# A graph kernel's second edge pass: the edge term is copied into the gather's slots by ScalarE, and the gather accumulates onto it

**Trace summary.** One profiled execution on the slowest core, in us unless ns is written; L12 is line 12 of the kernel. 1 busy time (PEld: TensorE's weight loads), 2 busy tenths in 40 slices (PEclk: granted clock), 3 DMA queues, 4 the chain that ended last, 5 costly groups with the idle time before them and its releaser, 6 DMA issues.

```text
span 2679.6 us, 42801 instructions
## 1 busy us (share of the span) xinstructions
PE 1791.4 (67%) x10667; PEld 1622.0 (61%) x10669; DVE 1181.6 (44%) x1642; ACT 894.9 (33%) x2327; POOL 1682.9 (63%) x1730
## 2 busy tenths in 40 slices
PE   0466666666666666658877777767777767407998
PEld 0466666666666566654766666666666666307996
DVE  6511111111111111114665565565565555598995
ACT  1444444444444444435111111110110111107885
POOL 3677777777777777752777777777777777301000
PEclk9666655555655655669655655565565666558999
DMA  3322222222222222212565665656656656417882
GB/s 78 94 72 74 73 74 73 72 75 78 72 74 73 73 72 76 74 44 83 167 170 165 174 172 163 172 165 170 172 167 171 171 162 172 133 36 244 256 258 96
DMA packets 310730, 332.39 MB, mean 124 GB/s; under 512 B 50899, under 2 KB 254972, under 8 KB 310714
## 3 DMA queue, kind: packets, MB, share of 16 engines
q0 software_dynamic: 67456, 165.54, 22.9%
q1 hardware_dynamic: 132682, 110.42, 14.0%
q10 hardware_dynamic: 110576, 56.24, 7.0%
HBM read 253.88 MB, written 79.36 MB: 124 GB/s over the span
## 4 chain that ended last, share of the span: by engine, by line
POOL 56%; issue 24%; PE 11%; DVE 5%; DMA 2%; ACT 2%; POOLq 0%; SPq 0%; DVEq 0%; ACTq 0%
POOL arena L599 28%; POOL arena L588 27%; PE acc L1362 7%; DVE arena L644 1%; DVE arena L918 1%; PE acc L1270 1%; DVE arena L877 1%; DMA arena<-h_d,arena 1%; PE acc L1389 0%; ACT arena L1013 0%; POOL arena L577 0%; POOL arena L613 0%; DVE arena L901 0%; DVE arena L910 0%; PE acc L1269 0%
## 5 line engine op out<-in xcount | busy, mean ns | idle before, releaser
L588 POOL DMA_INDIRECT arena<-h_d,arena x832 | 844.4, 1015 | 288.8 <-issue 264.8
L599 POOL DMA_INDIRECT arena<-kv_d,arena x832 | 800.8, 962 | 315.3 <-issue 253.0
L1228 PE MATMUL acc<-arena 128*128 128x128 f32 x1664 | 386.3, 426 | 230.8 <-ACT arena L1013 230.4
L1320 PE MATMUL acc<-we_s,arena 32*128 32x128 f32 x1664 | 377.8, 413 | 224.1 <-DVE arena L858 223.6
L1228 PEld LDWEIGHTS acc<-arena 128*128 128x128 f32 x1664 | 358.9, 327 | 237.4 <-issue 236.0
L1320 PEld LDWEIGHTS acc<-we_s,arena 32*128 32x128 f32 x1664 | 345.8, 311 | 249.0 <-DVE arena L858 247.1
L1013 ACT ACTIVATE arena<-arena 128x128 f32<-128x128 f32 x832 | 254.2, 387 | 591.9 <-DMA arena<-h_d,arena 591.6
L858 DVE TENSOR_TENSOR arena<-arena,acc 128x1024 f32<-128x1024 f32 x208 | 244.7, 1217 | 417.8 <-issue 315.9
L750 DVE COPY arena<-src_e 128x8 int32 (+1 forms) x104 | 18.3, 176 | 917.0 <-ACT arena L1013 917.0
L1108 ACT ACTIVATE arena<-acc 128x512 bf16<-128x512 bf16 x208 | 112.9, 594 | 917.5 <-issue 466.1
L1225 PEld LDWEIGHTS acc<-ones,arena 128*128 128x128 f32 x1664 | 307.3, 284 | 39.2 <-issue 39.2
(11 more groups left out here) (240 smaller groups left out, 1350.2 us busy)
## 6 DMA issues: line engine op xcount, KB each, us to landing
v_d<-arena ACTq DMA_DIRECT2D x104, 512.0 KB
arena<-v_d SPq DMA_DIRECT2D x104, 512.0 KB, 4.4
arena<-h_d,arena POOLq DMA_INDIRECT x832
arena<-kv_d,arena POOLq DMA_INDIRECT x832
arena<-attr_d SPq DMA_DIRECT2D x832, 16.0 KB
arena<-in_edge_attr SPq DMA_DIRECT2D x100, 128.0 KB, 2.5
attr_d<-arena SPq DMA_DIRECT2D x100, 128.0 KB
kv_d<-arena SPq DMA_DIRECT2D x6, 512.0 KB, 2.9
```

Source lines behind the costliest of these rows:

```text
L588: pool.indirect_dma_start(out=h_src[:, k, m, :], out_offset=None, in_=h_d, in_offset=bass.IndirectOffsetOnAxis(ap=src_ring[:, k, m:m + 1], ...
L599: pool.indirect_dma_start(out=kv_src[:, k, m, :, :].rearrange("p t f -> p (t f)"), out_offset=None, in_=kv_d, in_offset=bass.IndirectOffse ...
L1228: ins = T_.matmul(acc[:, bass.ds(b * P, P)], hot0[:, k, m, :], h_wgt[:, k, m, :], start=False, stop=True, skip_group_check=True)
L1320: ins = T_.matmul(bank(4 + j)[:, m * F:(m + 1) * F], attr_g[:, k, HALF * j + m, :], we_s[:, :], start=True, stop=True)
```

**Timings so far.**

| what | value |
|---|---|
| time, median of 3 | 2693.16 us (2684.97 to 2693.74) |
| span of the profiled execution | 2679.6 us |
| GpSimd busy | 1682.9 us, 63% of the span |
| TensorE busy (matmul) | 1791.4 us, 67% |
| VectorE busy | 1181.6 us, 44% |
| ScalarE busy | 894.9 us, 33% |
| DMA, mean rate | 124 GB/s |
| mean granted TensorE clock | 0.643 |
| second edge pass, first to last gather | 1251.8 to 2304.9 us |

**Reference program.**

```python
# 3,125 nodes of 128 features, 103,125 edges sorted by dst, 32 attributes an edge
h = jnp.maximum(_layernorm(x), 0.0)
x = x + _L0_gnn_ref(h, edge_index, edge_weight, ...)      # first edge pass
h = jnp.maximum(_layernorm(x), 0.0)
x = x + _L1_gnn_ref(h, edge_index, edge_attr, ...)        # second edge pass and the rest:

q = (x @ Wq + bq).reshape(n, 4, 32)
k = (x @ Wk + bk).reshape(n, 4, 32)
v = (x @ Wv + bv).reshape(n, 4, 32)
e = (edge_attr @ We).reshape(-1, 4, 32)
kj = k[src] + e
vj = v[src] + e
alpha = jnp.einsum('ehc,ehc->eh', q[dst], kj) / np.sqrt(32)
# softmax of alpha over the edges of each dst, then the weighted sum of vj, and dense layers
```

**Modification.** Two groups ahead of the gather, TensorE writes the edge term of a group into one of two pairs of PSUM banks (4 and 5, 6 and 7), and ScalarE copies it into both halves (k and v) of the group's slot in `kv_src`. The gather waits for this copy and adds the rows that it fetches onto the slot. VectorE's addition and the buffer `kv_edge` are gone: the product and the store read `kv_src`. ScalarE waits for the gather before it issues the store, and SyncE's attribute loads wait for TensorE's edge product.

```diff
 # GpSimd
                     pool.wait_ge(s_src1[k], i + 1)
+                    for j in range(2):
+                        pool.wait_ge(s_ekv[j], 4 * i + k + 1)
                     for m in range(G):
                         pool.indirect_dma_start(out=kv_src[:, k, m, :, :]..., in_=kv_d,
-                                                in_offset=...).then_inc(s_gath1[k], 16)
+                                                in_offset=...,
+                                                compute_op=ALU.add).then_inc(s_gath1[k], 16)
 # VectorE
-                    dve.wait_ge(s_vout[p], 16 + 16 * (2 * i + k // 2))
                     dve.wait_ge(s_gath1[k], 16 * G * i + 16 * G)
-                    for j in range(2):
-                        dve.wait_ge(s_edge[j], g_ + 1)
-                        V_.tensor_tensor(kv_edge[:, p, parts[j], :, :], kv_src[:, k, parts[j], :, :],
-                                         bank(4 + j)....to_broadcast([P, HALF, 2, F]), ALU.add).then_inc(s_kve[j], 1)
                     for j in range(2):
-                        V_.tensor_tensor(prod[:, j, :]..., kv_edge[:, p, parts[j], 0, :],
+                        V_.tensor_tensor(prod[:, j, :]..., kv_src[:, k, parts[j], 0, :],
                                          bank(2 + j)..., ALU.mult).then_inc(s_prod[j], 1)
 # ScalarE
+            def edges_of(g, k):
+                act.wait_ge(s_vout[k % 2], 8 * (g - k % 2))
+                for j in range(2):
+                    act.wait_ge(s_edge[j], 2 + g + 1)
+                    act.wait_ge(s_prod[j], g + 1)
+                    S_.activation(kv_src[:, k, HALF * j:HALF * (j + 1), :, :],
+                                  bank(4 + 2 * (k % 2) + j)....to_broadcast([P, HALF, 2, F]),
+                                  ACT.Copy).then_inc(s_ekv[j], 1)
+            def visits_of(g, k, landed, ahead):
+                if ahead:
+                    edges_of(g + EMBED, (k + EMBED) % 4)        # EMBED = 2
+                ...                                             # the one-hot copies, as before
+                act.wait_ge(s_gath1[k], landed)
+                act.dma_start(v_d[bass.ds(g, 1)]..., kv_src[:, k, :, 1, :]).then_inc(s_vout[k % 2], 16)
-                    act.wait_ge(s_kve[1], 2 + 2 * i + k + 1)
-                    act.dma_start(v_d[bass.ds(2 * i + k, 1)]..., kv_edge[:, k, :, 1, :]).then_inc(s_vout[k], 16)
 # TensorE, for group g: transposes as before, then
-                        pe.wait_ge(s_kve[j], 2 + g_)
-                        ... T_.matmul(bank(4 + j)[...], attr_g[...], we_s, ...)   # group g
+                embed(g + EMBED, k, ...)      # pe.wait_ge(s_ekv[j], g - 1); into bank(4 + 2 * k + j)
 # SyncE
-                    sp.wait_ge(s_kve[1], 1 + 2 * i + k)
+                    sp.wait_ge(s_edge[1], 1 + 2 * i + k)
```

More of the change, by code:

```diff
@@ L57, in gnn_kernel @@
     CHUNK = P // H
+    EMBED = 2
     NCH = V // CHUNK
@@ L191, in gnn_kernel @@
         kv_src = carve(4 * G * 2 * F).rearrange("p (k s t f) -> p k s t f", k=4, s=G, t=2)
-        kv_edge = carve(2 * G * 2 * F).rearrange("p (k s t f) -> p k s t f", k=2, s=G, t=2)
+        carve(2 * G * 2 * F)
         prod = carve(2 * HALF * F).rearrange("p (j n) -> p j n", j=2)
@@ L291, in gnn_kernel @@
         s_edge = sems("s_edge", 2)
-        s_kve = sems("s_kve", 2)
+        s_ekv = sems("s_ekv", 2)
         s_q = sems("s_q", 2)
@@ L599, in _ @@
                         pool.indirect_dma_start(out=kv_src[:, k, m, :, :].rearrange("p t f -> p (t f)"), out_offset=None, in_=kv_d,
-                                                in_offset=bass.IndirectOffsetOnAxis(ap=src_ring1[:, k, m:m + 1], axis=0)).then_inc(s_gath1[k], 16)
-            pool.wait_ge(s_score, NG)
+                                                in_offset=bass.IndirectOffsetOnAxis(ap=src_ring1[:, k, m:m + 1], axis=0),
+                                                compute_op=ALU.add).then_inc(s_gath1[k], 16)
+            pool.wait_ge(s_score, 1 + NG)
             for k in range(2):
@@ L619, in _ @@
             for k in range(2):
-                dve.sem_inc(s_kve[k], 2)
-            for k in range(2):
-                dve.sem_inc(s_prod[k], 1)
+                dve.sem_inc(s_prod[k], 4)
+            dve.sem_inc(s_score, 1)
             for k in range(4):
@@ L850, in _ @@
                 for k in range(4):
-                    g_, p = 4 * i + k, k % 2
+                    g_ = 4 * i + k
                     hot_of(g_ + 1, k + 1)
-                    dve.wait_ge(s_vout[p], 16 + 16 * (2 * i + k // 2))
                     dve.wait_ge(s_gath1[k], 16 * G * i + 16 * G)
+                    dve.wait_ge(s_score, 1 + g_)
                     parts = [slice(HALF * j, HALF * (j + 1)) for j in range(2)]
                     for j in range(2):
-                        dve.wait_ge(s_edge[j], g_ + 1)
-                        V_.tensor_tensor(kv_edge[:, p, parts[j], :, :], kv_src[:, k, parts[j], :, :],
-                                         bank(4 + j).rearrange("p (s f) -> p s f", s=HALF).unsqueeze(2).to_broadcast([P, HALF, 2, F]),
-                                         ALU.add).then_inc(s_kve[j], 1)
-                    for j in range(2):
-                        dve.wait_ge(s_kve[j], 2 + g_ + 1)
                         dve.wait_ge(s_q[j], g_ + 1)
-                        V_.tensor_tensor(prod[:, j, :].rearrange("p (s f) -> p s f", s=HALF), kv_edge[:, p, parts[j], 0, :],
+                        V_.tensor_tensor(prod[:, j, :].rearrange("p (s f) -> p s f", s=HALF), kv_src[:, k, parts[j], 0, :],
                                          bank(2 + j).rearrange("p (s f) -> p s f", s=HALF), ALU.mult).then_inc(s_prod[j], 1)
@@ L867, in _ @@
                     for j in range(2):
-                        dve.wait_ge(s_prod[j], 1 + g_ + 1)
+                        dve.wait_ge(s_prod[j], 4 + g_ + 1)
                         red = V_.tensor_reduce(score[:, bass.ds(G * g_ + HALF * j, HALF), :],
@@ L1102, in _ @@
             table_done(act)
[L1103 to L1109, removed]
-                    act.wait_ge(s_kve[1], 2 + 2 * i + k + 1)
-                    act.sem_inc(s_hop_act, 1)
-                    act.dma_start(v_d[bass.ds(2 * i + k, 1)].rearrange("g p s f -> p (g s) f"), kv_edge[:, k, :, 1, :]).then_inc(s_vout[k], 16)
@@ L1115, in _ @@
-            act.wait_ge(s_score, NG)
+            def edges_of(g, k):
[3 more added lines that the diff above has]
+                    act.wait_ge(s_prod[j], g + 1)
+                    act.sem_inc(s_hop_act, 1)
+                    S_.activation(kv_src[:, k, HALF * j:HALF * (j + 1), :, :],
+                                  bank(4 + 2 * (k % 2) + j).rearrange("p (s f) -> p s f", s=HALF).unsqueeze(2).to_broadcast([P, HALF, 2, F]),
+                                  ACT.Copy).then_inc(s_ekv[j], 1)
@@ new lines, in visits_of @@
+            def visits_of(g, k, landed, ahead):
+                if ahead:
+                    edges_of(g + EMBED, (k + EMBED) % 4)
+                for j in range(2):
+                    act.wait_ge(s_hott[j], g + 1)
+                    act.sem_inc(s_hop_act, 1)
+                    S_.activation(hot_t[:, k % 2, HALF * j:HALF * (j + 1), :],
+                                  bank(j).bitcast(bf16)[:, 0:HALF * P].rearrange("p (s e) -> p s e", s=HALF), ACT.Copy).then_inc(s_hotc[j], 1)
+                act.wait_ge(s_gath1[k], landed)
+                act.sem_inc(s_hop_act, 1)
+                act.dma_start(v_d[bass.ds(g, 1)].rearrange("g p s f -> p (g s) f"), kv_src[:, k, :, 1, :]).then_inc(s_vout[k % 2], 16)
@@ new lines, in _ @@
+            for g in range(EMBED):
+                for j in range(2):
+                    act.wait_ge(s_edge[j], 2 + g + 1)
+                    S_.activation(kv_src[:, g, HALF * j:HALF * (j + 1), :, :],
+                                  bank(4 + 2 * g + j).rearrange("p (s f) -> p s f", s=HALF).unsqueeze(2).to_broadcast([P, HALF, 2, F]),
+                                  ACT.Copy).then_inc(s_ekv[j], 1)
+            with act.Fori(0, NG // 4 - 1) as i:
+                for k in range(4):
+                    visits_of(4 * i + k, k, 16 * G * i + 16 * G, True)
@@ L1116, in _ @@
+            for k in range(4):
+                visits_of(NG - 4 + k, k, 16 * G * (NG // 4), k + EMBED < 4)
+            act.wait_ge(s_score, 1 + NG)
             for k in range(2):
@@ L1175, in _ @@
             pe.sem_inc(s_atr, 1)
+            for k in range(2):
+                pe.sem_inc(s_edge[k], 2)
             for k in range(4):
@@ L1306, in _ @@
             pe.wait_ge(s_n0dve, LAST(dve0))
-            with pe.Fori(0, NG // 2) as i:
-                for k in range(2):
[L1309 to L1317, removed]
-                        pe.wait_ge(s_kve[j], 2 + g_)
[L1319 to L1330, removed]
@@ new lines, in embed, with visits1 @@
+            def embed(g, k, landed):
+                pe.wait_ge(s_attr1[k], landed)
+                for j in range(2):
+                    if not isinstance(g, int) or g >= 2:
```

(33 more changed lines are left out.)

**Predicted.** The prediction took GpSimd's gathers, one every 1.25 us, to bound the second edge pass. It added 832 x 0.2 = 166 us to 2693 us for 2860 us, range 2680 to 3250, with slower at 0.70.

**After the run.** New time over old: 1.190, so slower.

| what | before | after |
|---|---|---|
| time, median of 4 | 2693.45 us | 3205.98 us (3191.16 to 3220.72) |
| ratio, 95% interval | | 1.190 (1.184 to 1.196) |
| span of the profiled execution | 2679.6 us | 3197.5 us |
| first gather of the second pass begins | 1251.8 us | 1276.2 us |
| first to last gather | 1053.1 us | 1536.3 us |

The kernel became 19% slower: its four executions lie between 3191 and 3221 us, those of the kernel before between 2685 and 2698 us. The spans differ by 517.9 us: 24.4 us ahead of the pass, 483.2 us in it and 10.3 us behind it.

What follows compares the result with a forecast made beforehand.

Steps and rivals of the forecast that it cites:

- What bounds the pass: Second edge pass, 1252 to 2305 us: GpSimd sets the pace, one gather every 1.25 us (0.95 work, 0.30 issue), 832 gathers.
- I take +0.2 us a gather: Gathers of the edge pass: growth from GpSimd's descriptor work or the transfer, 832 x 0.2 = 166 us, giving 2860 us.
- The transfer: Gathers on the DMA engines: 0.47 us each; doubled, 0.94 + 0.28 for other queues = 1.22 us, just under 1.25.
- The new wait of the gather on the copy should not bind: Edge pass: 2 us of landing is far below the two groups by which ScalarE's copies run ahead.
- case for a gain: Edge pass: accumulating costs GpSimd nothing, DMA at most double; 17 us plus 2 us at the end saved, 2674 us; faster 0.10.
- VectorE's last addition: End of the edge pass: the addition after the last group, 2.35 us, goes away.
- VectorE's lighter work: Edge pass, part of the case for a gain: takes the gather from its mean of 962 ns to 942, 17 us.

**Why the direction was right and the size wrong.**

**What bounds the pass: right.** The forecast put GpSimd's gathers on the path, at 1.25 us each, with nothing taken from it by the change. The pass grew by 483.2 us, and the busy time of the gathers by 483.8 us.

**The cause, outright.** In this second edge pass GpSimd's gathers set the pace before and after, and the gather is now told to add (`compute_op=ALU.add`). A gather that adds keeps GpSimd busy for 1540 ns where a plain one takes 947 ns (medians). 832 of them run one after the other, so 832 x 0.593 = 493 us of the measured 512 us; by the means, 1544 against 962 ns, it is 484 us. With accumulation alone put into the kernel before, and none of the new copies and waits, it took 3215 us; with accumulation alone taken out of the changed kernel, that took 2770 us.

**The step that failed: "I take +0.2 us a gather".** The forecast added 832 x 0.2 us to the time of the kernel before. It named two costs that might grow, GpSimd's work and the transfer, and gave them one mid-size figure, 166 us, with no measured accumulating gather to size it by. The measured term is 0.58 to 0.59 us, three times that, all of it time for which GpSimd is busy with the gather. The point of 2860 us was 346 us too low, and the measured 3206 us lies near the upper end of its range of 2680 to 3250.

**The transfer: the doubling was right, and it didn't bind.** The forecast took the transfer at twice 0.47 us of all 16 DMA engines a gather, with the other queues just under the pace of 1.25 us. It was 0.94 us. With the same number of accumulating rows at half the bytes each, the kernel took 3192 us and a gather still took GpSimd 1541 ns. The first accumulating gather of the pass, with none issued in the 85 us ahead of it, took 1.59 us, so it isn't a full queue either. What the gather moves isn't what it costs GpSimd. Nor does the number of rows carry most of it: with 64 rows instead of 128 the accumulating gather still took 1412 ns and the plain one 902 ns, so 510 ns of the extra stay when half the rows go.

**"The new wait of the gather on the copy should not bind": right as the kernel stands, wrong as a reason.** The forecast held that GpSimd would not wait for ScalarE's copies, as they run two groups ahead. With gathers of 1.54 us a group lasts 14.8 us, and after the first gather nothing holds GpSimd back. With the gather made plain again the changed kernel took 2770 us, 2.7% over the kernel before, and its pass 1095.6 us against 1053.1. The forecast counted how far the copies run ahead (two groups), and a lead only bridges a delay; it doesn't help where the loop's own time is above the pace. That loop (TensorE's product with q, transposes and edge product, then ScalarE's copies, at a granted clock of 0.51) takes 10.5 us a group, GpSimd's plain gathers 8 x (0.947 + 0.30) = 10.0. With the gather plain and the build of the one-hot matrix replaced by a memset, every gather was short, GpSimd waited for the copies ahead of 59 of the 104 groups, and the kernel still took 2763 us, against 2710 us for the kernel before on that occasion. So the forecast's case for a gain, 2674 us with free accumulation, was out of reach for this order as it ran: with a gather that costs no more than the plain one it took 1.9 to 2.7% more than the kernel before.

**Terms that the sum left out.** The first gather waits for ScalarE's first copy, and so for TensorE's projections of all node blocks: it begins at 1276.2 us instead of 1251.8, 24 us. The other kernels with this order began it between 1269.3 and 1294.8 us, those with the old order between 1248.4 and 1251.8, so the delay is the order's and its size is uncertain. Behind the pass 10.3 us more were spent. The forecast took off 2.35 us there, for VectorE's last addition. From the last gather's begin to the last scatter matmul's begin it became 1.4 us less (335.2 and 333.8 us), as VectorE went on 3.8 us after the last gather's begin instead of 3.0. From the last scatter matmul's begin to the end of the span the kernel before took 39.5 us and the one after 51.2, in dense layers that the change doesn't touch; TensorE's granted clock there was 1.00 and 0.81 before, and 0.64, 0.50 and 0.77 after. Two other runs speak against putting these 11.7 us down to the change: the same stretch took 47.6 us at a clock of 0.70 in the kernel before with accumulation alone, and 41.1 us at 0.89 in the changed kernel with gathers of 64 rows.

**VectorE's lighter work: no gain.** The additions that were dropped were off the path. The forecast's case for a gain had them bring a gather from its mean of 962 ns to the usual 942, 17 us. In the trace of the kernel before, 196 gathers begin during an addition, and none of them is longer than usual. The 15 ns between its mean and its median, 13 us in all, come from 16 gathers that began during other VectorE instructions, 14 of them during the build of the one-hot matrix, which stays. With the plain gather and no addition the gathers had a mean of 1013 ns, longer than the 962 of before.

**What to carry to other kernels.**

Here, moving an addition into a gather took it from an engine with slack and put 593 ns a gather on the engine that issues the gathers. Where that engine already sets the pace, work taken from an engine off the path gives nothing back, so any growth of a gather is a loss; measure one accumulating gather by itself before the kernel is built around it. And when work is computed ahead, add up the loop that computes it: the lead has to bridge delays, but the loop's time per group has to be below the pace.

**What the runs showed of the hardware.**

**Accumulation on GpSimd.** A gather that adds takes GpSimd 593 ns more than a plain one for 128 rows (1540 against 947 ns) and 510 ns more for 64 (1412 against 902); at 512 B a row instead of 1 KB it took 1541 ns for 128. The transfer cost the 16 DMA engines twice as much, 0.94 against 0.47 us a gather.

**The one-hot build on VectorE holds up a gather that begins during it.** In the changed kernel with the gather made plain, some gathers took up to 1.95 us. Its timeline, of VectorE and of GpSimd:

```profile
1706.62 1.22 DVE L846 TENSOR_TENSOR arena<-iota,slot_e 128x1024 bf16<-128x1024 f32 x1
1707.62 1.04 POOL L602 DMA_INDIRECT arena<-kv_d,arena  x1 [0.30 <-issue]
...
1718.09 1.22 DVE L846 TENSOR_TENSOR arena<-iota,slot_e 128x1024 bf16<-128x1024 f32 x1
...
1718.98 1.14 POOL L602 DMA_INDIRECT arena<-kv_d,arena  x1 [0.30 <-issue]
```

The first gather begins 0.22 us before a one-hot build ends and is 0.10 us longer than the usual 0.94; the second begins 0.33 us before the end of the next and is 0.20 us longer. So it goes for all 103 gathers that begin during a build: each is longer by the remaining time less 0.11 to 0.14 us, up to 1.0 us. Of the 729 others none is longer, though 128 of them began during VectorE's product and 103 during its reduction. Nor is it the length of the instruction: in the kernel before, VectorE's additions are as long as the build (1.22 us), with one input from SBUF and one from PSUM, and none of the 196 gathers that began during them was longer. With the build replaced by a memset no gather took over 963 ns. How much it costs hangs on where the two fall against each other. In the kernel before they all but missed each other (84 of the 101 gathers that began during the build did so in its last 0.1 us). With accumulation alone put into it they met in 103 of 104 groups, and the mean was 1597 ns, against 1544 in the changed kernel. The Trainium skill, "SBUF — State Buffer", section "Who interferes with whom", says that a VectorE instruction with two inputs from SBUF contends with a GpSimd instruction that reads SBUF; the one-hot build has two such inputs, and these gathers agree.

**TensorE's clock ahead of the pass and behind it.** In the changed kernel with the gather made plain the granted clock was 0.50 (the lower level, 1.2 GHz) from 1240 to 1280 us, where in the kernels before and after it was 1.00 from 1240 to 1260 us (2.4 GHz). The kernel before with accumulation alone had 0.50 there too, so neither the plain gather nor the new order is needed for it. The projections then ran slower, and the first gather began at 1290.0 us instead of 1276.2. So 14 of the 38 us by which that pass began later than before aren't the order's.

```profile
1240.00:1260.00 20.00, 19.36 (x42) 8.01 (x40) 2.47 (x7) 3.84 (x8) 0.00 (x0) 0.50 0.16 47
1260.00:1280.00 20.00, 20.00 (x43) 7.95 (x41) 4.15 (x6) 6.64 (x13) 0.00 (x0) 0.50 0.00 0
```

These are two windows of the changed kernel with the plain gather: the busy us and instructions of TensorE's matmuls, its weight loads, VectorE, ScalarE and GpSimd, then the granted clock, the busy share of the DMA engines, and GB/s.

The dense layers at the end show a lower clock too, in windows of the kernel before and then of the kernel after:

```profile
2641.00:2660.00 19.00, 14.72 (x72) 8.65 (x72) 8.94 (x14) 8.48 (x13) 0.00 (x0) 1.00 0.15 42
2660.00:2679.60 19.60, 12.95 (x56) 7.46 (x55) 4.58 (x7) 5.53 (x9) 0.00 (x0) 0.81 0.14 42
```

```profile
3147.00:3166.00 19.00, 15.28 (x49) 8.68 (x49) 7.87 (x12) 6.93 (x10) 0.00 (x0) 0.64 0.10 28
3166.00:3185.00 19.00, 17.44 (x52) 10.49 (x52) 3.33 (x6) 4.96 (x8) 0.00 (x0) 0.50 0.10 28
3185.00:3197.50 12.50, 6.67 (x28) 3.33 (x26) 2.54 (x4) 2.57 (x5) 0.00 (x0) 0.77 0.15 44
```

128 matmuls in 38.6 us against 129 in 50.5 us: the 10 us behind the pass lie here. Over the kernels tried, the time from the last scatter matmul's begin to the end went with the clock granted in it, whatever the edit: 39.5 us at 0.91 (the kernel before), 41.1 at 0.89 (the changed kernel with 64 rows), 47.6 at 0.70 (the kernel before with accumulation alone), 51.2 at 0.63 (the changed kernel). Why the clock was lower in some runs isn't settled.
